# Turning the shared expert's second product: weights stationary, sums turned back by TensorE in the finish

### Which function is being tuned?

```python
x = _layernorm(x + attention(x))            # x: (4, 1024, 128); the "memory" stage of the kernel
flat = x.reshape(4096, 128)                 # x1 in the kernel
logits = flat @ router_w.T                  # 8 experts, the best 2 of each token, with weights
out = zeros_like(flat)
for e in range(8):
    out = out + square(relu(flat @ w_fc[e].T)) @ w_proj[e].T * combine[:, e:e + 1]
out = out + square(relu(flat @ shared_fc.T)) @ shared_proj.T      # the shared expert, hidden width 512
x = _layernorm(x + out)
```

### Which lines change?

`down` has the weights as its stationary side and the turned hidden values, 512 columns, as its moving side: 4 matmuls of 512 columns for a group where there were 16 of 128. Its result is turned (features on the partitions), each of the 4 waits only for its own quarter of the hidden values, `add_shared` adds the turned `x1T` in place of the `xrow` rows, and `keep_x` waits until the buffer of `x1T` that it overwrites has been added. In the finish `shared` has the turned `y_all` as its stationary side and the identity as its moving side, in 4 matmuls of 128 columns for a bank where there was one of 512.

```diff
--- before.py
+++ after.py
@@ -951,15 +951,12 @@
                                  x1T[:, g % XR].rearrange("p t c -> p (t c)"), start=True, stop=True
                                  ).then_inc(up_done, 1)
 
-            def down(g, t):
-                if t == 0:
-                    pe.wait_ge(hid_done, g * FC + FC)
-                    if g:
-                        pe.wait_ge(added, g)
-                for q in range(FC):
-                    last = nc.tensor.matmul(spo[:, t * D:(t + 1) * D], shid[:, g % 2, q, t * P:(t + 1) * P],
-                                            w2[:, E, q, :], start=(q == 0), stop=(q == FC - 1))
-                if t == GT - 1:
+            def down(g, q):
+                pe.wait_ge(hid_done, g * FC + q + 1)
+                if g and q == 0:
+                    pe.wait_ge(added, g)
+                last = nc.tensor.matmul(spo[:], w2[:, E, q, :], shid[:, g % 2, q, :], start=(q == 0), stop=(q == FC - 1))
+                if q == FC - 1:
                     last.then_inc(down_done, 1)
 
             def tail(i):
@@ -1012,8 +1009,8 @@
                     if g + 3 < NG:
                         turn_y(g + 3)
                     down(g - 1, 3)
-                for t in range(GT):
-                    down(NG - 1, t)
+                for q in range(FC):
+                    down(NG - 1, q)
             return tail, rest
 
         def scalar(act):
@@ -1039,6 +1036,7 @@
                 act.wait_ge(xT_done, g + 1)
                 if g >= XR:
                     act.wait_ge(up_done, (g - XR + 1) * FC)
+                    act.wait_ge(added, g - XR + 1)
                 nc.scalar.copy(x1T[:, g % XR].rearrange("p t c -> p (t c)"), px[:]).then_inc(xT_kept, 1)
 
             def slope(g):
@@ -1233,8 +1231,9 @@
 
             def add_shared(g):
                 dve.wait_ge(down_done, g + 1)
-                nc.vector.tensor_tensor(y_all[:, group(g), :], spo[:].rearrange("p (t c) -> p t c", c=D),
-                                        xrow[:, 0, group(g), 0:D], ALU.add).then_inc(added, 1)
+                dve.wait_ge(xT_kept, g + 1)
+                nc.vector.tensor_tensor(y_all[:, group(g), :], spo[:].rearrange("p (t c) -> p t c", c=P),
+                                        x1T[:, g % XR], ALU.add).then_inc(added, 1)
 
             def table_of_tiles():
                 dve.wait_ge(total_done, 1)
@@ -1603,9 +1602,9 @@
         def tensor(pe):
             def shared(n):
                 g, ts = PARTS[n]
-                nc.tensor.matmul(bank(n)[:, ts.start * D:ts.stop * D], ident[:],
-                                 y_all[:, g * GT + ts.start:g * GT + ts.stop, :].rearrange("p t d -> p (t d)"),
-                                 start=True, stop=False)
+                for t in ts:
+                    nc.tensor.matmul(bank(n)[:, t * D:(t + 1) * D], y_all[:, g * GT + t, :], ident[:],
+                                     start=(t == ts.start), stop=False)
 
             def picks(n):
                 g, ts = PARTS[n]
```

### What does the profiler show before the change?

One profiled execution on the slowest core, in us unless ns is written; L12 is line 12 of the kernel. 1 busy time (PEld: TensorE's weight loads), 2 busy tenths in 40 slices (PEclk: granted clock), 3 DMA queues, 4 the chain that ended last, 5 costly groups with the idle time before them and its releaser, 6 DMA issues.

```text
span 495.6 us, 7568 instructions
## 1 busy us (share of the span) xinstructions
PE 453.4 (91%) x2192; PEld 294.8 (59%) x2192; DVE 362.5 (73%) x843; ACT 354.5 (72%) x551; POOL 291.7 (59%) x248
## 2 busy tenths in 40 slices
PE   8897999999999988878769999969999999999984
PEld 4333334433333333345557777759999999999732
DVE  6887999999999999999788776543333333555256
ACT  2889899999999999953636667437667667566417
POOL 3374667777777787882767677704555555655400
PEclk9998999999999999999979999979999999999999
DMA  8022126664434343200111111131222221222094
GB/s 274 5 85 85 44 87 216 215 219 148 153 131 153 132 152 130 89 1 6 52 43 50 38 50 56 54 93 48 72 67 78 74 61 56 62 65 60 15 352 153
DMA packets 41192, 48.55 MB, mean 98 GB/s; under 512 B 5616, under 2 KB 25266, under 8 KB 41152
## 3 DMA queue, kind: packets, MB, share of 16 engines
q1 hardware_dynamic: 35792, 39.07, 24.0%
q0 software_dynamic: 5216, 8.70, 5.6%
q10 hardware_dynamic: 144, 0.31, 0.3%
HBM read 19.17 MB, written 29.11 MB: 97 GB/s over the span
## 4 chain that ended last, share of the span: by engine, by line
DVE 38%; PE 34%; issue 8%; POOL 8%; ACT 7%; DMA 3%; SPq 0%; DVEq 0%; POOLq 0%; ACTq 0%
PE routed_ph L1438 13%; PE routed_po L1451 13%; DVE memory_y_raw L753 11%; DVE memory_prod L744 10%; POOL table_scratch L1129 7%; DVE memory_feat L729 4%; PE memory_nsum L596 3%; PE routed_px L1426 2%; ACT finish_xo L1645 2%; ACT memory_feat L376 1%; DVE dispatch_xrow L1197 1%; DMA finish_pick<-pick_scratch 1%; DVE memory_query L724 1%; ACT memory_feat L380 1%; DVE memory_inv_den L720 1%
## 5 line engine op out<-in xcount | busy, mean ns | idle before, releaser
L479 POOL TENSOR_TENSOR memory_feat<-memory_feat,memory_p_tok 128x1024 f32<-128x1024 f32 x64 | 121.8, 1934 | 45.4 <-ACT memory_feat L387 44.3
L596 PE MATMUL memory_nsum<-memory_feat,tri 128*128 128x512 f32 x256 | 116.6, 597 | 6.6 <-ACT memory_last_rows L396 3.6
L1414 POOL DMA_INDIRECT pick_scratch<-routed_ob,routed_xg x71 | 70.5, 993 | 75.2 <-DVE routed_ob L1535 61.7
L596 PEld LDWEIGHTS memory_nsum<-memory_feat,tri 128*128 128x128 f32 x256 | 47.4, 191 | 65.0 <-issue 55.8
L1129 POOL DMA_INDIRECT table_scratch<-dispatch_xrow,dispatch_slot x64 | 61.9, 966 | 27.9 <-issue 21.8
L1484 ACT ACTIVATE routed_rel<-routed_ph 128x512 f32<-128x512 f32 x71 | 42.4, 597 | 47.1 <-PE routed_ph L1438 47.1
L1535 DVE TENSOR_SCALAR routed_ob<-routed_po,routed_xg 128x128 f32<-128x128 f32 x71 | 22.6, 348 | 72.0 <-PE routed_po L1451 72.0
L1438 PE MATMUL routed_ph<-routed_xs,routed_w1c 128*128 128x256 f32 (+1 forms) x368 | 73.5, 344 | 0.0
L1451 PE MATMUL routed_po<-routed_w2c,routed_hid 128*128 128x128 f32 x568 | 71.1, 275 | 0.5 <-ACT routed_hid L1493 0.5
L744 DVE TENSOR_TENSOR memory_prod<-memory_nsum,memory_query 128x1024 f32<-128x1024 f32 x58 | 68.3, 1216 | 0.3 <-PE memory_nsum L596 0.2
L1451 PEld LDWEIGHTS routed_po<-routed_w2c,routed_hid 128*128 128x128 f32 x568 | 67.0, 192 | 0.8 <-ACT routed_hid L1493 0.7
(11 more groups left out here) (188 smaller groups left out, 648.7 us busy)
## 6 DMA issues: line engine op xcount, KB each, us to landing
table_scratch<-memory_blank SPq DMA_DIRECT2D x68, 260.0 KB, 2.6
finish_pick<-pick_scratch SPq DMA_DIRECT2D x16, 256.0 KB, 5.6
routed_xg<-table_scratch SPq DMA_DIRECT2D x25, 130.0 KB, 2.3
w<-w_up SPq DMA_DIRECT2D x9, 256.0 KB, 2.8
w<-w_down SPq DMA_DIRECT2D x9, 256.0 KB, 3.2
x_tok<-x SPq DMA_DIRECT2D x4, 512.0 KB, 3.8
out<-finish_xo SPq DMA_DIRECT2D x7, 256.0 KB, 2.3
routed_xg<-table_scratch SPq DMA_DIRECT2D x21, 65.0 KB, 1.9
```

What stands on the lines that cost most here:

```text
L479: nc.gpsimd.tensor_tensor(v, v, pv, ALU.mult).then_inc(wfeat_done, 1)
L596: last = nc.tensor.matmul(nsum[:, o:o + 512], tri[:], feat[:, i % U, h, q * 512:(q + 1) * 512], start=True, stop=True)
L1414: nc.gpsimd.indirect_dma_start(out=pick_dram, in_=ob[:, u, h, :], in_offset=None, out_offset=bass.IndirectOffsetOnAxis(ap=xg[:, t % XU, h, ...
```

### How fast was the old version?

| | |
|---|---|
| median of 3 runs | 496.93 us (496.21 to 511.95) |
| profiled execution | 497.46 us, span 495.6 us |
| TensorE busy | 453.4 us (91%) |
| VectorE busy | 362.5 us (73%) |
| ScalarE busy | 354.5 us (72%) |
| GpSimd busy | 291.7 us (59%) |
| `down` matmuls (L960) | 256 passes, 34.6 us of TensorE |
| `up` matmuls (L950) | 64 passes, 35.3 us of TensorE |

### What was predicted before the run?

The prediction took GpSimd's scatters to bound dispatch and the wait for picked rows to cover the finish's extra 0.5 us. With at most 0.3 us passed on by early groups, the sum was about minus 0.3 us: 496.6 us, range 494.4 to 499.2.

### What happened to the run time?

Change in run time: +0.5%.

The changed kernel is slower by half a per cent: 499.20 us median of 13 runs (497.25 to 502.61) against 497.16 us for the kernel before (13 runs), ratio 1.005 with an interval of 1.0031 to 1.0069. Its profiled execution took 499.7 us, with a span of 497.9 us. One of the 13 runs of the kernel before, at 511.95 us, was a slow one and is not in the ratio, and the ratio is not the quotient of the two medians, which is 1.004.

The account below looks back on a forecast made before the run.

Parts of the forecast that it names:

- The routed stage starts no later, as GpSimd's scatters hold dispatch: Dispatch: from 281.00 us scatters run one behind another, the last issued at 321.68, landing 2.27 us later; routed waits for it.
- The new down saves 0.3 us a group: Dispatch: 8 passes take about 3.5 us where 32 took 3.81; 2.4 us less in all, mostly under the scatters.
- Only one down is left behind the last square, and TensorE ends 2.9 us earlier: Last group of dispatch: TensorE ends about 2.9 us earlier but waits that much longer for routed rows; nothing gained.
- The copy into x1T comes 1.5 us later at group 4 and this is absorbed: Dispatch: keep_x's new wait puts the copy behind group 1's add; absorbed, as TensorE first runs an up not needing it.
- The way to 504.5 us: Dispatch, strongest way to a slower end: keep_x wait passed on in groups 3 to 7, 5 times 1.5 us, delaying scatters.
- The short passes cost 0.5 us in the finish, inside a wait of 0.69 us: Finish openings: 60 short passes take about 7.1 us for 6.61, while TensorE waits 0.69 us for the picked rows.
- The 0.5 us more fits into that: Start of the finish: the short passes' extra 0.5 us fits into TensorE's 0.69 us wait for the picked rows.
- the small gain that it summed to: Whole kernel: about minus 0.3 us, as only groups ahead of 281 us can pass something on, at most 0.3 us.

### Why was the prediction wrong?

The main cause of the slowdown is a fetch of TensorE's instructions. In the changed kernel a 16 KB packet of them, which takes about 1.1 us of one DMA engine, falls on the last scatter of expert rows. That scatter lands 3.59 us after its issue instead of 2.09, the loads of the finish wait for it, and the statistics of the finish's second output bank start 2.2 us later. With 64 idle instructions added ahead, which move the packet out of the way, the changed kernel took 497.76 us against 497.90 for the kernel before on the same chip, a ratio of 0.9985 (0.9968 to 1.0002); without them the ratio to the kernel before was 1.005 and, measured again, 1.0034. The other way round, the kernel before with only the short passes in its finish measured 0.9999, and 1.0068 once 128 idle instructions had put a packet on that scatter. The Trainium skill, page "Runtime: NRT & Kernel Launch", section "Instruction fetch mechanics", says that an engine's instructions are refilled in blocks of 16 KiB, 256 instructions, over a DMA queue of its own, at a cost that is "mostly hidden". By the size the trace agrees: 4701 and 4409 instructions of TensorE, 18 and 17 packets of 16 KB. By the cost it agrees for TensorE itself, whose only wait there is put down to the picked rows. The transfer beside it landed 1.5 us late, and that was not hidden.

- **The routed stage starts no later, as GpSimd's scatters hold dispatch.** Right in what came of it. The first routed rows came at 326.64 us for 326.49, and the new dispatch alone measured 0.9997 of the kernel before. But the chain of the changed kernel runs over the rewritten matmuls from 272.27 us on and is back at the scatters only at 302.80 us, where they had been the chain from 281.00 on. The two paths ended within 0.07 us of each other, which the prediction did not foresee, so that part is luck.
- **The new down saves 0.3 us a group.** The sign was right, the size too large: the last group's passes took 3.67 us for 3.81, so 0.14, and 1.1 us in all instead of 2.4. The end of the launch didn't come earlier for it.
- **Only one down is left behind the last square, and TensorE ends 2.9 us earlier.** Wrong, without effect. All four downs of the last group still wait for the add of the group before, which frees their bank: they start at 319.50 us with an idle of 0.88 us put down to `y_all`, and the wait for routed rows is 3.47 us, not 6. The kernel before has the same 0.88 us at its last down, put down to the same add. The finer waits on the hidden values were read, the unchanged wait on the bank was not.
- **The copy into x1T comes 1.5 us later at group 4 and this is absorbed.** Right. It started at 272.27 us instead of 270.71, the router's product behind it waited no more than 0.3 us, and a scatter that had started at 302.73 us started at 302.80. The way to 504.5 us, with this passed on in five groups, didn't come.
- **The short passes cost 0.5 us in the finish, inside a wait of 0.69 us.** Right as far as it goes: 6.86 us for 6.61, so 0.25 instead of 0.5, and with the old dispatch they measured 0.9999.
- **The step that failed** is the one that took the end of that wait as fixed. "The 0.5 us more fits into that" treats the arrival of the picked rows as independent of what TensorE's program looks like. It isn't: the program's length ahead of the finish and its density there set when the next packet of instructions goes through the DMA engines. In the prediction TensorE's instructions had a price in time and none in transfers. The scatter's landing, taken as it had been, went from 2.09 to 3.59 us, and the wait of 0.69 us, into which 0.5 us was to fit, became 2.03 us although the passes ahead of it took only 0.25 us longer. The forecast of 496.6 us with an upper bound of 499.2 missed by 2.6 us, and the measured interval excludes the small gain that it summed to.

How the 1.5 us of landing became more than 2 is only in part known. In the profile of the changed kernel TensorE, idle for 2.03 us before the picked rows came, ran its next stretch at a clock of 0.50, and its first eight passes on them took 5.41 us; with the new dispatch and the old finish, at the whole clock, they took 3.71. The same half clock came in both kernels with 128 idle instructions, after an idle of 2.00 and of 2.30 us. In a second profile of the changed kernel the idle was 1.80 us and the clock stayed at 1.00; there the load for the second bank landed last, and the statistics were still 15.39 us behind the last routed result, against 15.79 with the half clock and 12.53 to 13.50 in the four kernels without a late landing. The late landing comes first in every case, as the idle ends with the rows that wait for it. How much of the loss the clock adds is open, as the one late profile at the whole clock had another load on its path. The times of the changed kernel also spread more, from 497.25 to 502.61 us over its first 13 runs.

That the packet and the scatter share one DMA engine is read from the order of packets: the scatter's last two start at the moment the packet ends (469.8 us), while its other 30 have started by 469.1. The Trainium skill, page "DMA: Bandwidth & Descriptors", section "Queues, rings and completion order", has a DMA engine go round its queues a whole packet at a time, and the trace agrees with that. These packets explain some 0.7 us, from 469.1 to 469.8. Between the last of them and the landing there is another 1.0 us where the kernel before has 0.3, and no run here shows what fills it.

The kernel before shows the same delay, in dispatch. The scatters issued at 303.99 and 284.79 us (issues from 303.9 to 304.1 and from 284.7 to 284.9 us; the last number is us to landing):

```profile
table_scratch<-dispatch_xrow,dispatch_slot POOLq DMA_INDIRECT x1, 3.9
...
table_scratch<-dispatch_xrow,dispatch_slot POOLq DMA_INDIRECT x1, 4.4
```

The packets of TensorE's instructions (queue 8) from 305.60 to 305.65 us and from 286.55 to 286.60:

```profile
q8 instruction: 1, 0.02, 155.0%
...
q8 instruction: 1, 0.02, 188.6%
```

Such a packet went through while each of the two was under way, and they landed after 3.9 and 4.4 us; the last scatter of dispatch, with none, took 2.27. Nothing waited for those two, as the routed stage waits for the last. So a delay of this kind stood in the trace before the change; what the change did was to move it under a transfer that everything waits for.

### What carries over to other kernels?

When a change alters how many instructions an engine runs, even where it costs no time, look for the "instruction" packets in the DMA queues before and after, and whether one now lies under a transfer that everything waits for. If both halves of a change are harmless alone and slow together, test with idle instructions in a known wait before giving the change up: here 64 of them took back the whole loss. A wait that ends with a transfer isn't a fixed date on which slack can be booked.

### What was unexpected of the hardware?

- One 16 KB packet of instructions occupied a DMA engine for 1.0 to 1.2 us and delayed a scatter of 32 tiny packets by 1.3 to 1.6 us, in four profiles of four; in four without such an overlap the landing was 2.08 or 2.09 us.
- TensorE's clock was at 0.50 behind an idle of 2.00, 2.03 and 2.30 us in this place, and stayed at 1.00 behind one of 1.80 us and of 0.47 to 0.95 us.
- Idle instructions are not free in a wait: 80 of them, each a check of a semaphore long reached, stretched TensorE's wait of 4.7 us to 6.1 us, while 48 in a wait of 3.4 us left it at 3.4 to 3.6 us.
- The float32 passes of 128 and of 512 columns cost nearly the same by the column: 32 short ones took 3.81 us and 8 long ones 3.67 us for the same product.
